# Two transformer layers on one core: block-diagonal keys by a GpSimd product, set-up among the first stages, own orders for the first and last iterations

## The diff under test

1. The key blocks are made by a GpSimd product of the keys with a mask `hm` (which of the 4 heads of a 32-row group a row belongs to); each score matmul then contracts over the 32 rows of its group, not over 128.
2. `select` goes. The selected entries of `Sb` hold GONE = -2^120; GpSimd multiplies the exponentials with `Sb` (`product` in place of `norm_top`), and the copy of the transposed result scales by 1/GONE, at which all others vanish.
3. The division by the sum moves behind the value matmul: `spread_share` (GpSimd) spreads the reciprocals, a transpose turns them, and `cross_norm` (VectorE) multiplies. The value bias is folded into the output bias.
4. The set-up is cut into pieces that stand among the stages of iterations 0 and 1.
5. Iterations 0 to 2 and 8 to 10 have orders of their own on each engine, and the order of the iterations between them is another as well.

The diff, cut:

```diff
-    GONE = -1.0e30
+    GONE = -2.0 ** 120
...
-            def spread(dst, src, moved):
-
-                for h in range(NH):
-                    sp.dma_start(dst[D * h:D * h + D, :, h, :], src[D * h:D * h + D, :, :]).then_inc(moved, 16)
...
-            def norm_top(pair, b, c):
+            def spread_share(pair, b):
+
+                pool.wait_ge(rc_ok, after(pair, 2, b + 1))
+                pool.wait_ge(pe_o2, after(pair - 1, 2, b + 1))
+                pool.sem_inc(passed, 1)
+                g.tensor_copy(rcx[:, b, :].rearrange("p (h d) -> p h d", d=D),
+                              rc[:, :, None].to_broadcast([L, NH, D])).then_inc(rcx_ok, 1)
+
+            def product(pair, b, c):
+
                 h = 4 * c
-                pool.wait_ge(rc_ok, after(pair, 2, b + 1))
-                pool.wait_ge(sel_ok, after(pair, 8, 4 * b + c + 1))
+                pool.wait_ge(rep2_ok, after(pair, 2 * NH, b * NH + h + 4))
+                pool.wait_ge(E_ok, after(pair, 8, 4 * b + c + 1))
                 pool.wait_ge(pe_pcT, after(pair - 1, 8, 4 * b + c + 1))
-                g.tensor_tensor(P[:, b, h:h + 4, :], E_[:, h:h + 4, :],
-                                rc[:, h:h + 4, None].to_broadcast([L, 4, LC]), ALU.mult).then_inc(P_ok, 1)
+                g.tensor_tensor(P[:, b, h:h + 4, :], E_[:, h:h + 4, :], Sb[:, h:h + 4, :], ALU.mult) \
+                    .then_inc(P_ok, 1)
+
+            def blocks(dst, src, n):
+
+                return g.tensor_tensor(dst[:, :, :, :].rearrange("p j b t -> p j (b t)"),
+                                       src[:, :, :].rearrange("p b t -> p (b t)")[:, None, :].to_broadcast([C, 4, n]),
+                                       hm[:, :, None].to_broadcast([C, 4, n]), ALU.mult)
+
+            def window_blocks(w):
+                pool.wait_ge(hm_ok, 2)
+                pool.wait_ge(k1T_ok, after(w, 1))
+                pool.wait_ge(pe_S1, after(w - 1, 4))
+                pool.sem_inc(passed, 1)
+                blocks(kbd1, k1T, TP).then_inc(kbd1_ok, 1)
+
+            def cross_blocks(w):
+                pool.wait_ge(kcT_ok, after(w, 1))
+                pool.wait_ge(pe_Sc, after(w - 1, 8))
+                pool.sem_inc(passed, 1)
+                blocks(kbdc, kcT, 2 * LC).then_inc(kbdc_ok, 1)
...
+                if b == 0:
+                    dve.wait_ge(P_ok, after(pair - 1, 8, 4 + c + 1))
+                else:
+                    dve.wait_ge(P_ok, after(pair, 8, c + 1))
                 for h in hs:
                     dve.wait_ge(max2_ok, after(pair, 2 * NH, b * NH + h + 1))
                     dve.sem_inc(passed, 1)
                     v.match_replace(Sb[:, h, :], top[:, b, h, 8:16], S1[:, h % 4, :], GONE).then_inc(rep2_ok, 1)
 
-            def select(pair, b, c):
...
-                v.scalar_tensor_tensor(E_[:, h:h + 4, :], Sb[:, h:h + 4, :], GONE / 2, E_[:, h:h + 4, :],
-                                       ALU.is_lt, ALU.mult).then_inc(sel_ok, 1)
...
+            def cross_norm(pair, b):
+
+                dve.wait_ge(rcT_ok, after(pair, 2, b + 1))
+                dve.wait_ge(pe_y2, after(pair - 1, 1))
+                v.tensor_tensor(ocT[:, b, :], bank(OC_BANK[b], C, 0, L), rcT[:, b, :], ALU.mult).then_inc(ocT_ok, 1)
...
-                a.copy(pcT[:, 4 * c:4 * c + 4, :], bank(PCT_BANK[t], LC).rearrange("p (h t) -> p h t", h=4)) \
+                a.mul(pcT[:, 4 * c:4 * c + 4, :], bank(PCT_BANK[t], LC).rearrange("p (h t) -> p h t", h=4), 1.0 / GONE) \
                     .then_inc(pcT_ok, 1)
...
-                mm(bank(SC_BANK[t], L, 0, 4 * LC), qcT[:, b, :], kbdc[:, b, 4 * c:4 * c + 4, :]
-                   .rearrange("p h k -> p (h k)")).then_inc(pe_Sc, 1)
+                g = slice(32 * c, 32 * c + 32)
+                mm(bank(SC_BANK[t], L, 0, 4 * LC), qcT[g, b, :], kbdc[g, :, b, :]).then_inc(pe_Sc, 1)
...
-            iterations(body)
+            iterations((fill_0, fill_1, fill_2), body, (drain_0, drain_1, drain_2))
```

More of the change, by code:

```diff
@@ L247, in pixart_layers_kernel, with iterations @@
         w_small, w_big = one("w_small"), one("w_big")
-        mixb_in = one("mixb_in")
-        su_pe, su_act, su_dve = one("su_pe"), one("su_act"), one("su_dve")
-        mods_ok, ones0, half_ok = one("mods_ok"), one("ones0"), one("half_ok")
+        fold_pe, fold_dve, fold_act = one("fold_pe"), one("fold_dve"), one("fold_act")
+        rows_pe, rows_ok, mix_pe, ada_pe, ada_ok = sems("rows_pe rows_ok mix_pe ada_pe ada_ok")
+        scond_ok, mixh_ok = sems("scond_ok mixh_ok")
+        mods_ok = one("mods_ok")
         DEPTH = 4
-        def iterations(body):
-            for i in range(PAIRS + DEPTH - 1):
-                body(i, range(max(0, i - PAIRS + 1), min(DEPTH, i + 1)))
+        def iterations(fill, body, drain):
+            for first in fill:
+                first()
+            for i in range(DEPTH - 1, PAIRS):
+                body(i)
+            for last in drain:
+                last()
         S1_BANK = [3, 4, 5, 3]
@@ L366, in store, with fill_0, fill_1, fill_2 @@
                 sp.dma_start(os[0:SHIFT, :, :], x4[L - SHIFT:L, :, :]).then_inc(x4_out, 16)
-            def body(i, live):
-                i1, i2, i3 = i - 1, i - 2, i - 3
[L370 to L388, removed]
-            iterations(body)
+            def fill_0():
+                i = 0
+                load(i)
+                ln_columns()
+                bias_rows()
+            def fill_1():
+                i, i1 = 1, 0
+                load(i)
+                values_to_M(i1)
+                x_to_M(i1)
+                values_to_B(i1)
+            def fill_2():
+                i, i1, i2 = 2, 1, 0
+                load(i)
+                x_to_B(i2)
+                values_to_M(i1)
+                x_to_M(i1)
+                values_to_B(i1)
+            def body(i):
+                i1, i2, i3 = i - 1, i - 2, i - 3
+                load(i)
+                values_to_M(i1)
+                x_to_B(i2)
+                store(i3)
+                values_to_B(i1)
+                x_to_M(i1)
+            def drain_0():
+                i1, i2, i3 = 7, 6, 5
+                store(i3)
+                x_to_B(i2)
+                x_to_M(i1)
+                values_to_M(i1)
+                values_to_B(i1)
+            def drain_1():
+                i2, i3 = 7, 6
+                x_to_B(i2)
+                store(i3)
+            def drain_2():
+                i3 = 7
+                store(i3)
+            iterations((fill_0, fill_1, fill_2), body, (drain_0, drain_1, drain_2))
             sp.wait_ge(x4_out, after(PAIRS - 1, 32))
@@ L552, in _, with fill_0, fill_1 @@
-            iterations(body)
+            def fill_0():
+                i = 0
+                pool.wait_ge(pe_z0, after(i - 1, 1))
+                normalise(mv0_ok, ln0_ok, z0_ok, x0, mv0, ln0, z0, EPS0, i)
+                prototypes_norm(i)
+                zeros()
+                pool.wait_ge(mods_ok, N_MODS)
+                pool.wait_ge(h1T_ok, after(i - 1, 2))
+                columns(modm, modm_ok, 0, NW, i)
+            def fill_1():
+                i, i1 = 1, 0
+                pool.wait_ge(pe_z1, after(i1 - 1, 1))
+                normalise(mv1_ok, ln1_ok, z1_ok, x1, mv1, ln1, z1, EPS1, i1)
+                pool.wait_ge(pe_z0, after(i - 1, 1))
+                normalise(mv0_ok, ln0_ok, z0_ok, x0, mv0, ln0, z0, EPS0, i)
+                pool.wait_ge(h1T_ok, after(i - 1, 2))
+                columns(modm, modm_ok, 0, NW, i)
+                pool.wait_ge(h2T_ok, after(i1 - 1, 2))
+                columns(modw, modw_ok, NW, NBK, i1)
+                window_blocks(i1)
+                keep_x1(i1)
+                prototypes_norm(i)
+                cross_blocks(i1)
@@ new lines, in fill_2 @@
+            def fill_2():
+                i, i1, i2 = 2, 1, 0
+                pool.wait_ge(pe_z2, after(i2 - 1, 1))
+                normalise(mv2_ok, ln2_ok, z2_ok, xA, mv2, ln2, z2, EPS1, i2)
+                shift(i2, 0, 0)
+                shift(i2, 0, 1)
+                pool.wait_ge(pe_z1, after(i1 - 1, 1))
+                normalise(mv1_ok, ln1_ok, z1_ok, x1, mv1, ln1, z1, EPS1, i1)
+                shift(i2, 0, 2)
+                pool.wait_ge(h2T_ok, after(i1 - 1, 2))
+                columns(modw, modw_ok, NW, NBK, i1)
+                pool.wait_ge(pe_z0, after(i - 1, 1))
+                normalise(mv0_ok, ln0_ok, z0_ok, x0, mv0, ln0, z0, EPS0, i)
+                product(i2, 0, 0)
+                window_blocks(i1)
+                product(i2, 0, 1)
+                shift_top(i2, 0)
+                prototypes_norm(i)
+                shift(i2, 0, 3)
+                keep_x1(i1)
+                shift(i2, 1, 0)
+                pool.wait_ge(h1T_ok, after(i - 1, 2))
+                columns(modm, modm_ok, 0, NW, i)
+                shift(i2, 1, 1)
+                product(i2, 0, 2)
+                product(i2, 0, 3)
+                cross_blocks(i1)
+                shift(i2, 1, 2)
+                product(i2, 1, 0)
```

(177 more changed lines are left out.)

1372 lines of the change are left out of this document (850 added, 522 removed).

## What the kernel has to compute

```python
# layer 0: one-head attention to ctx, router, 3 experts, gate
nx = layer_norm(x) * gamma + beta
evidence = softmax((nx @ Wq) @ (ctx @ Wk).T * C**-0.5) @ (ctx @ Wv)
combined = concat([nx, evidence, cond])
routed = sum_e softmax(combined @ router_W + router_b)[e] * (silu(combined @ e_w1[e] + e_b1[e]) @ e_w2[e] + e_b2[e])
x = x + sigmoid(silu(combined @ gate_w1 + gate_b1) @ gate_w2 + gate_b2) * (routed @ out_w + out_b)
# layer 1: sh, sc, g (3 each) = silu(cond) @ w_ada + b_ada;  16 heads of 8 channels
h = ln(x) * (1 + sc1) + sh1           # self-attention in windows of 64, rolled by 32
q, k, v = split(roll(h @ w_qkv + b_qkv, -32))
x = x + g1 * (roll(softmax(q @ k.T / sqrt(8)) @ v, 32) @ w_so + b_so)
h = ln(x) * (1 + sc2) + sh2           # cross-attention to the 16 best of 120
scores = (h @ w_q + b_q) @ (ctx @ w_kv + b_kv)[k].T / sqrt(8)
top_s, top_i = top_k(scores, 16)
x = x + g2 * (softmax(top_s) @ v[top_i] @ w_co + b_co)
h = ln(x) * (1 + sc3) + sh3           # SwiGLU, 512 hidden
a, b = split(h @ w_m1 + b_m1)
x = x + g3 * ((silu(a) * b) @ w_m2 + b_m2)
```

## The kernel as it stood

| | |
|---|---|
| time, median of 3 runs | 531.0 us (530.54 to 532.93) |
| profiled execution, its own time | 534.21 us |
| its span | 532.4 us |
| TensorE busy | 423.1 us (79%) |
| VectorE busy | 407.3 us (77%) |
| ScalarE busy | 342.0 us (64%) |
| GpSimd busy | 259.1 us (49%) |
| mean granted TensorE clock | 0.92 |

### Profiler output for the unedited kernel

The page is one execution under the profiler, slowest core; times in us unless marked ns, Lnnn a source line. Parts: engine busy times, 40 slices in busy tenths (PEclk is TensorE's granted clock), DMA queues, the critical chain, the costliest instruction groups (busy, mean ns, idle before and its releaser), DMA issues. The chain is left out here.

```text
span 532.4 us, 12563 instructions
## 1 busy us (share of the span) xinstructions
PE 423.1 (79%) x3497; PEld 297.8 (56%) x3497; DVE 407.3 (77%) x2038; ACT 342.0 (64%) x800; POOL 259.1 (49%) x428
## 2 busy tenths in 40 slices
PE   3685668769889989998999799989988874775445
PEld 2564526545756765676567656765666544543324
DVE  1423042799989998999899989989998999498800
ACT  0424526457868877896888778877977773466223
POOL 5500200344485557555755576466637463527512
PEclk9759679998999999999999999999999998698558
DMA  8200000101010101010101010101010001000000
GB/s 249 73 1 20 7 11 14 29 22 30 3 31 21 40 2 31 22 38 2 34 22 37 2 33 22 36 13 25 23 34 10 7 22 34 20 1 20 2 0 10
DMA packets 21422, 14.01 MB, mean 26 GB/s; under 512 B 6228, under 2 KB 20874, under 8 KB 21354
## 3 DMA queue, kind: packets, MB, share of 16 engines
q1 hardware_dynamic: 17650, 9.22, 6.8%
q10 hardware_dynamic: 3112, 1.97, 1.3%
q0 software_dynamic: 592, 2.03, 1.1%
HBM read 6.06 MB, written 1.05 MB: 13 GB/s over the span
## 5 line engine op out<-in xcount | busy, mean ns | idle before, releaser
L463 POOL TENSOR_TENSOR E_<-S,top 128x480 f32<-128x480 f32 x64 | 63.7, 1000 | 73.9 <-DVE top L620 73.6
L482 POOL TENSOR_TENSOR P<-E_,rc 128x480 f32<-128x480 f32 x64 | 66.7, 1057 | 13.6 <-issue 10.6
L632 DVE MATCH_REPLACE8 Sb<-top,S 128x120 f32<-128x120 f32 x256 | 65.7, 271 | 0.0
L624 DVE MATCH_REPLACE8 S<-top,S 128x120 f32<-128x120 f32 x256 | 65.6, 269 | 0.0
L620 DVE MAX8 top<-S 128x8 f32<-128x120 f32 x256 | 53.5, 272 | 15.8 <-ACT S L934 15.8
L1191 PE MATMUL ps<-kbdc,qcT 128*128 128x480 f32 x128 | 59.7, 575 | 0.7 <-ACT qcT L1036 0.7
L628 DVE MAX8 top<-S 128x8 f32<-128x120 f32 x256 | 53.2, 272 | 0.0
L1194 PE MATMUL ps<-ident,P 128*120 128x128 f32 x256 | 42.5, 300 | 12.7 <-POOL P L482 12.2
L1194 PEld LDWEIGHTS ps<-ident,P 128*120 128x120 f32 x256 | 32.9, 151 | 27.7 <-issue 21.9
L1191 PE MATMUL ps<-kbd,q1T 128*64 128x512 f32 x128 | 35.9, 670 | 12.7 <-issue 12.7
L426 POOL TENSOR_SCALAR ln<-mv 128x2 f32<-128x2 f32 x32 | 8.6, 269 | 76.5 <-issue 70.5
(11 more groups left out here) (206 smaller groups left out, 1044.4 us busy)
## 6 DMA issues: line engine op xcount, KB each, us to landing
kbd<-k1T SPq DMA_DIRECT2D x128, 8.0 KB
kbdc<-kcT SPq DMA_DIRECT2D x128, 7.5 KB
ew<-in_L_xcond_e_w ACTq DMA_DIRECT2D x1, 1152.0 KB
xM<-xA SPq DMA_DIRECT2D x8, 128.0 KB, 2.1
xB<-xM SPq DMA_DIRECT2D x8, 128.0 KB
c<-in_ctx SPq DMA_DIRECT2D x8, 120.0 KB, 2.2
vcM<-vcA SPq DMA_DIRECT2D x8, 120.0 KB
vcB<-vcM SPq DMA_DIRECT2D x8, 120.0 KB, 2.5
```

The source lines that it names most:

```text
L463: g.tensor_tensor(E_[:, h:h + 4, :], S[:, b, h:h + 4, :], top[:, b, h:h + 4, 0:1].to_broadcast([L, 4, LC]), ALU.subtract) \
L482: g.tensor_tensor(P[:, b, h:h + 4, :], E_[:, h:h + 4, :], rc[:, h:h + 4, None].to_broadcast([L, 4, LC]), ALU.mult).then_inc(P_ok, 1)
L624: v.match_replace(S1[:, h % 4, :], top[:, b, h, 0:8], S[:, b, h, :], GONE).then_inc(rep1_ok, 1)
L632: v.match_replace(Sb[:, h, :], top[:, b, h, 8:16], S1[:, h % 4, :], GONE).then_inc(rep2_ok, 1)
```

## On the chip

Change in run time: -3.0%.

The kernel after the change takes 515.1 us (median of 4 runs, 513.96 to 516.91) against 531.1 us: a ratio of 0.970 (95% interval 0.966 to 0.973). The span of its profiled execution is 513.5 us (before 532.4).

What follows compares the result with a forecast made beforehand. VectorE was taken to bound the middle before the change, TensorE to be the closest limit after it. Gains of 22 us (middle), 17 (filling) and 14 (draining), together 53 off 531, gave 478 us, 8 times in 10 between 462 and 495.

Steps and rivals of the forecast that it cites:

- five shorter middle iterations: Middle: eight selections per pair leave VectorE, so an iteration takes about 47.5 us; 4.4 x 5 = 22 us gained.
- a shorter filling: Start: a 2 us GpSimd product replaces 16 key transfers (11.8 us of issue); with earlier input statistics about 17 us gained.
- the draining iterations: Last iterations: selections left out, shorter key path and separate order should give about 14 us.
- the two terms for the ends: Filling and draining iterations: gains of about 17 us and about 14 us.
- the separate order: Draining iterations: their own order, one of three sources claimed for the gain of about 14 us.
- VectorE busy 19.5 of 27 us: Draining iterations before the change: the profile reading given with the expected gain of about 14 us.
- The size of the middle's gain: Middle iterations: 4.4 us gained each; selections take 5.6 us off VectorE, leaving it about 44.5 us.
- two products of 0.3 us: VectorE, per pair: two small products come in for the normalisation, estimated at 0.3 us each.
- TensorE as the next limit at 47 to 48 us: Middle iteration: TensorE, with two more transposes, stays 47 to 48 us busy and becomes the closest limit.
- The way to a slower end that the prediction named: Four engines wait for one another: 55 us per iteration, no gain at ends, 545 us; slower by over 0.5%: 0.03.

## Looking back

### Why the prediction was wrong

The prediction was 478 us (462 to 495); measured were 515.1 us. It was the sum of three terms: 22 us from five shorter middle iterations, 17 us from a shorter filling, 14 us from the draining iterations. In the profiled executions the five middle iterations gave 17.0 us, the time up to the first selection of pair 1 gave 5.1 us, and the time from the first selection of pair 6 to the end grew by 3.2 us: 18.9 us where 53 were forecast.

- **The main cause of the measured gain** is VectorE's work in the middle. The eight selections per pair are gone from the engine that is busy 95% of an iteration, and an iteration went from 51.8 to 48.4 us while VectorE's busy time went from 49.4 to 46.0 us. From the first selection of pair 1 to that of pair 6 this is 17.0 of the 18.9 us by which the profiled span fell. Putting work of the selection's shape back on VectorE alone, with nobody reading it, raised the time from 515.1 to 548.7 us, with 33.9 us of it in the same five iterations. The new order of the middle iterations was not measured by itself; VectorE's idle time in one is 2.4 us before and after, so the difference lies in its work. The short key path is needed too: with the transfers put back in place of the GpSimd products, a middle iteration took 54.9 us with the same work on VectorE.

- **The step that failed is the two terms for the ends**, 17 and 14 us, of which 1.9 us came in sum. The forecast took the orders made for the first and last iterations for a gain without a row that showed one, and put the cost of a lower TensorE clock at nothing. Two things took the gain, of like size. With iterations 2 and 8 to 10 in the order of the middle, and nothing else changed, the two ends were 12.9 us shorter and the kernel took 501.4 us, 13.7 us less. With the own orders kept and the score matmuls contracting over 128 rows instead of 32 (other scores come out, so this is for its time alone), TensorE's clock was at half for 68 us instead of 113, and the ends were 13.2 us shorter; the kernel took 513.3 us, since the middle lost 9.3 us. With both changes the ends were 19.5 us shorter. So each costs 6 to 13 us, more where the other is there too. That it is the clock by which the 128 rows win at the ends is argued, not shown: at the full clock their own matmuls are longer (six took 2.65 us instead of 1.08), and the granted clock is what the traces show to be better.

- **The filling** brought less than its 17 us. The first selection started 15.8 us sooner, but some 4 us of VectorE's work had been moved behind it; with the middle's order, which does not move it, it was 12.3 us. The key path is most of this: with the key transfers put back the first selection came 11.2 us later. Up to the first selection of pair 1 only 5.1 us were left, and VectorE idled 14 of the 61.3 us of pair 0's iteration, which had taken 50.6 us. About 2 us of that are a stop of TensorE that no run explains.

- **The draining iterations** were to give 14 us by the selections left out, the shorter key path and "the separate order". They cost 3.2 us instead: 6.7 us lost from pair 6's to pair 7's first selection, 3.5 us won after it. The reading behind the term, VectorE busy 19.5 of 27 us, shows an engine that waits, which less work on it does not shorten. From the last statistics of pair 7 to its first selection a chain runs through GpSimd, TensorE and ScalarE: 9.9 us before, 9.6 us with the own order, 10.3 us with the middle's. VectorE idled 7.1, 8.6 and 5.8 us of it: the own order does the remaining selections of pair 6 before this chain begins, and the middle's order keeps a group of them for it. The rest of the 5.8 us that the own orders cost in this part was not traced to single steps.

- **The size of the middle's gain was too high**: 4.4 us per iteration were expected, 3.4 came, and VectorE's work fell to 46.0 us, not to 44.5. Counted by what each instruction adds to VectorE's busy time in one middle iteration, the selections had cost 4.89 us, not 5.6, since each began before its forerunner ended. The normalisation costs 0.49 us, where two products of 0.3 us had been estimated. The prediction left out two tiny VectorE operations, of 6 and 2 values per row, that grew from 0.16 to 1.05 us and from 0.17 to 0.53 us; a third operation shrank from 0.76 to 0.45 us. In the kernel after, the first of them took 1.04 to 1.05 us in the four iterations in which a GpSimd product of the exponentials ran beside it, and 0.16 us in the four others; before, none ran beside it and it took 0.16 us in all eight. The Trainium skill, page "SBUF — State Buffer", section "Who interferes with whom", says that a VectorE instruction with two inputs in SBUF and a GpSimd instruction reading SBUF exclude one another. The trace agrees with it for this operation, which has two SBUF inputs. No run took GpSimd's products away from beside it.

- **TensorE as the next limit at 47 to 48 us** was wrong, and not what held the gain back. Its busy time fell to 45.2 us, because score matmuls on different groups of 32 rows overlap: six took 1.08 us, against 2.65 us when they were made to contract over 128 rows, and with 128 rows TensorE was busy 47.5 us per iteration, as forecast. The Trainium skill, page "TensorE: Matmul & The Clock Gate", section "Part 3: Packing small matmuls — row/col tiling", says that tiles at different row positions run at the same time; the trace agrees.

- **The way to a slower end that the prediction named**, engines waiting for one another in a fixed order, did not come in the middle, where VectorE waited only 2.4 us per iteration before and after. It came at both ends.

Even with the middle's order everywhere from iteration 2 on, the kernel takes 501.4 us, 6 us above the forecast range. In that run pair 0's iteration takes 50.7 us as before the change, though VectorE has 4 us less to do in it: VectorE now idles 6.4 us there, at a granted clock of 0.77 where it had been 0.97. With 128 rows as well the clock was 0.96 and the iteration took 47.9 us. From pair 6's first selection to the end it takes 118.2 us against 120.8 us. Work taken off VectorE shortens a stretch only as far as no other engine's work or chain of waits fills it.

### What to carry to other kernels

An order made for the first or last iterations is a change to be measured by itself: here the generic order, with absent parts left out, was 13.7 us faster than the orders made for the ends. A gain in the filling is worth what is still there one iteration later, so compare the start of the same step pair by pair and not only the time to the first result, and look whether the order has moved work across that step. Where an engine must wait for a chain through other engines, keep independent work for that time rather than doing it before the chain begins. When two changes each win back a loss, measure them together and compare the parts of the span, since the total can hide one of them: here 128 rows won 13.2 us at the ends and lost 9.3 us in the middle.

### What the runs showed of the hardware

- Matmuls over 32 rows that lie in different groups of rows overlap: six instructions of 480 columns took 1.08 us, against 2.65 us over 128 rows.
- With the same instructions in the same order, contracting the scores over 32 rows instead of 128 went with a lower granted clock: at half (1.2 GHz) for 113 us of the span against 68 us, and for 96 against 58 us with the middle's order at the ends. In the kernel after it stayed at half from 98 to 122 us. In the last 14 us of that stretch TensorE was busy without a gap, and the window scores over 32 rows lay in it. Why it stayed there was not separated further.
- A VectorE operation on 6 values per row with two inputs in SBUF took 0.16 us in all eight iterations of the kernel before, none of them with a GpSimd instruction beside it, and 1.04 to 1.05 us in the four iterations of the kernel after with a GpSimd product beside it.
- TensorE stopped 1.3 to 2.1 us between two matmuls of the same group (the sums of the window attention), once or twice in each of the seven profiles, for nothing that the profile shows. In the kernel after it did so twice, 1.96 us in pair 0's iteration and 1.58 us in a middle one, which took 50.2 instead of 48.4 us from load to load.
